# Queries of four elements before the attention, those of the other 28 inside it, in a gated cross-attention and expert layer

## The chip, the cores and the metric

The kernel runs on one core of one Trainium2 chip. Its engines are TensorE (PE in the profile, its weight loads PEld), VectorE (DVE), ScalarE (ACT), GpSimd (POOL) and SyncE (SP, which here only starts transfers). Each runs its own list of instructions in order and waits on semaphores for the others. The metric is the device time of one execution in microseconds (us), as the median of several runs; smaller is better.

## What is computed

There are 32 elements of 100 query rows (128 channels) and 1444 context rows (64 channels). The reference, cut to what matters:

```python
def attention(x, z, Wq, Wkv, Wo):          # x: 32x100x128 (normed), z: 32x1444x64, 16 heads of 8
    Q = (x @ Wq.T).reshape(B, xN, 16, 8)
    KV = (z @ Wkv.T).reshape(B, zN, 2, 16, 8)
    attn = softmax(einsum('bqhd,bkhd->bhqk', Q, KV[:, :, 0]) * 8 ** -0.5)
    return einsum('bhqk,bkhd->bqhd', attn, KV[:, :, 1]).reshape(B, xN, 128) @ Wo.T

x = x + tanh(g_xattn) * attention(layernorm(x), ctx_512, Wq, Wkv, Wo)
x = x + tanh(g_ffn) * experts(layernorm(x), wqkv, w1, w2)   # best 2 of 8 experts for each row
```

## The kernel before

**The attention of one element** has 12 steps m of two units each; a unit is one tile of at most 128 keys for half of the 16 heads. For each unit TensorE makes the scores (`scores`, four matmuls, L1377), ScalarE takes their exp out of PSUM into `probs` (`exps`, L762), and TensorE multiplies the result with v (`product`, L1391). In step m TensorE makes the scores of units 2m and 2m+1 and the products of 2m-2 and 2m-1. ScalarE makes the two exps of a step one right after the other.

**The maxima.** Softmax needs the greatest score of each row before its exps. So scores are made once more, coarsely, one element ahead: `make_scores` (L1276) makes 39 tiles per element out of `q_block` (q with zeros for all other heads, made by GpSimd in `block_q`, L578) and `k_hi`, and VectorE takes the maximum of each (`take_max`, L910). `join_max` and `part_max` make of them a row that goes into the stacked operand `q_stack` by a transfer.

**Operands in three parts.** q and k are held as sums of three bf16 numbers. For k of each element ScalarE copies `k_full` (L673) and `k_hi` (L682), GpSimd makes `k_mid`, `k_rest` and `k_lo` in twelve pieces (`part_k`, L589 to L594), and SyncE transfers the parts into `k_stack`. For q, ScalarE makes `q_full` and the first part (`take_q`), VectorE the other two (`split_q`, L885 to L887), and SyncE transfers them into `q_stack`.

**The order around the change** is written out by hand. Small work is named by a kind, an element or group, and a number: `s` one tile of coarse scores, `k` and `v` half of an element's keys or values, `m` the transposition of the maxima, `o` the transposition of the sums, `z` the transposition of the divided heads (ScalarE copies the result as `o_norm`, L723), `y` the output projection, `n` and `r` the transposed second norm and the routing products of a group of elements (copies `x_turned`, L730, and `mixed`), `c` the counts. `schedule` puts each at a step m of an element and there in a place a, b or c: TensorE does "a" after the scores of unit 2m, "b" after those of 2m+1, "c" after the two products. ScalarE and VectorE go through the same list. `schedule` also gives VectorE small steps (`then`), which follow the work of a step. All uses of PSUM of these kinds go round three banks in this order (`lay_out`); a use waits on TensorE until the earlier one of its bank has been copied or reduced (`freed`). `FIRST` is what comes before the first step of element 0.

**The head.** x comes in four transfers of eight elements. VectorE takes the statistics of all 32 (`statistics`, L890), mean and reciprocal root for all of them (`norm`, with ScalarE's square root), and then eight chunks of four elements go through normalisation (`norm_chunk`, L877), four transposes (`turn_chunk`, L1237), a copy into `xt` (L646), one matmul with Wq for 400 rows (`make_q`, L1245), `take_q` and `split_q`. `xt` lies in the space of `probs`. Only then do TensorE and VectorE go through `FIRST[2:]`. GpSimd fills `q_stack`, `maxes`, `v_ones` and a strip of `k_stack` with constants, and waits for all constants before the first `part_k`.

After the attention come the sorting of rows by expert, the expert stage and the addition.

## Time and profile before

| what | before |
|---|---|
| median of three runs | 1421.04 us (1418.22 to 1421.8) |
| the profiled execution | 1424.66 us |
| its span, first to last instruction | 1422.8 us |
| TensorE busy in the span | 1246.7 us (88%) |
| VectorE busy | 998.8 us (70%) |
| ScalarE busy | 859.8 us (60%) |
| GpSimd busy | 572.9 us (40%) |

The page gives sums over the whole span. Since the kernel has a head, an attention stage and an expert stage with different limits, the windows view, which gives the busy time of each engine in any stretch, says more, and the timelines show what stands next to what. In a timeline an entry is start, duration, engine, line and operation, "x2" is two instructions in one entry, and square brackets hold the engine's idle time before it with what ended it. Durations of matmuls end at a modelled point, so those of neighbours overlap.

### The profile page before, as it was taken

Reading aid. Unit: us, or ns where it says so; the run is one execution under the profiler, and the core shown is the slowest. Engines: PE = TensorE matmul, PEld = TensorE weight load, DVE = VectorE, ACT = ScalarE, POOL = GpSimd, SP = SyncE. Lnnn points to the kernel's source line nnn. Section 1 sums busy time; section 2 is a strip of 40 time slices with the busy share of each in tenths; the row PEclk is TensorE's granted clock in tenths of the full one; section 3 lists DMA queues with packets and bytes.
Section 4 is the critical chain, followed back from the end, with each engine's and each line's share of the span. In section 5 each row is a group of like instructions: output and inputs, shape, how many; then the busy total and the mean of one; then the engine's idle time right before and its main releaser. Section 6 shows DMA issues by size and latency. Waiting matters only on the chain.

```text
span 1422.8 us, 33598 instructions
## 1 busy us (share of the span) xinstructions
PE 1246.7 (88%) x12768; PEld 748.5 (53%) x12768; DVE 998.8 (70%) x2282; ACT 859.8 (60%) x1460; POOL 572.9 (40%) x576
## 2 busy tenths in 40 slices
PE   2689999999998999999999999998999999179991
PEld 1235555555555555555555555555555556157871
DVE  5967777777777767777777777777777782524443
ACT  2227777666766667667666666676667668035440
POOL 5133444433643254336433643364336403524441
PEclk9759999999999999999999999999999999579996
DMA  4436676656666556566656665666666652312215
GB/s 106 50 48 81 84 88 85 85 76 80 92 82 78 71 79 87 74 81 88 88 74 78 89 88 73 86 84 85 77 80 93 84 66 103 85 46 56 59 54 148
DMA packets 94528, 114.26 MB, mean 80 GB/s; under 512 B 38388, under 2 KB 63604, under 8 KB 94242
## 3 DMA queue, kind: packets, MB, share of 16 engines
q1 hardware_dynamic: 88962, 103.96, 52.5%
q0 software_dynamic: 5408, 8.15, 2.5%
q8 instruction: 104, 1.70, 0.6%
q14 instruction: 54, 0.44, 0.1%
HBM read 25.57 MB, written 10.30 MB: 25 GB/s over the span
## 4 chain that ended last, share of the span: by engine, by line
PE 74%; DVE 10%; issue 6%; ACT 4%; DMA 2%; POOL 2%; SPq 1%; ACTq 0%; POOLq 0%; DVEq 0%
PE ps L1391 20%; PE ps L1276 18%; PE ps L1377 17%; DVE maxes L910 5%; PE ps L1443 4%; PE ps L1265 4%; PE ps L1254 4%; PE ps L1454 2%; ACT probs L762 2%; POOL sorted_rows L565 2%; PE ps L1463 1%; SPq L529 1%; DMA xs<-in_x 1%; DMA expert_out<-v_ones,t_dest 1%; DVE xn L877 1%
## 5 line engine op out<-in xcount | busy, mean ns | idle before, releaser
L910 DVE TENSOR_REDUCE maxes<-ps 128x1 f32<-128x482 f32 (+3 forms) x1248 | 754.5, 650 | 200.9 <-PE ps L1276 194.7
L762 ACT ACTIVATE probs<-ps 128x800 f32<-128x800 f32 (+1 forms) x768 | 612.6, 839 | 203.7 <-PE ps L1377 200.0
L1276 PE MATMUL ps<-k_hi,q_block 128*128 128x482 bf16 (+3 forms) x1248 | 412.8, 382 | 47.3 <-ACT o_norm L723 28.8
L1377 PE MATMUL ps<-q_stack,k_stack 98*128 98x200 bf16 (+1 forms) x3072 | 359.7, 251 | 4.1 <-issue 3.4
L1391 PE MATMUL ps<-probs,v_ones 128*32 128x200 f32 x6144 | 343.5, 340 | 4.3 <-issue 4.3
L1377 PEld LDWEIGHTS ps<-q_stack,k_stack 98*128 98x128 bf16 (+1 forms) x3072 | 269.4, 101 | 97.7 <-issue 47.5
L589 POOL TENSOR_TENSOR k_mid<-k_full,k_hi 128x361 bf16<-128x361 f32 x128 | 112.2, 877 | 506.8 <-ACT k_hi L682 496.5
L1391 PEld LDWEIGHTS ps<-probs,v_ones 128*32 128x32 f32 x6144 | 161.0, 109 | 151.7 <-issue 77.3
L1276 PEld LDWEIGHTS ps<-k_hi,q_block 128*128 128x128 bf16 (+1 forms) x1248 | 110.1, 99 | 204.1 <-DVE maxes L910 81.9
L594 POOL TENSOR_TENSOR k_lo<-k_rest,k_mid 128x361 bf16<-128x361 f32 x128 | 112.9, 882 | 10.0
L673 ACT ACTIVATE k_full<-ps 128x361 f32<-128x361 f32 (+1 forms) x88 | 50.9, 607 | 104.2 <-PE ps L1254 80.5
L591 POOL TENSOR_TENSOR k_rest<-k_full,k_hi 128x361 f32<-128x361 f32 x128 | 111.9, 874 | 0.0
L578 POOL TENSOR_TENSOR q_block<-q_part,hmask 128x1600 bf16<-128x1600 bf16 x32 | 91.9, 2872 | 22.3 <-PE ps L1276 18.5
L565 POOL DMA_INDIRECT sorted_rows<-choice,place x64 | 64.0, 1000 | 77.1 <-DVE place L1120 50.3
L695 ACT ACTIVATE v_ones<-ps 128x256 f32<-128x256 f32 (+1 forms) x128 | 50.3, 435 | 68.5 <-PE ps L1265 68.5
L565 POOL DMA_INDIRECT expert_out<-v_ones,t_dest x57 | 55.2, 968 | 90.0 <-DVE v_ones L1215 87.7
L1443 PE MATMUL ps<-k_stack,v_ones 128*128 x228 | 79.3, 472 | 0.0
L1254 PE MATMUL ps<-ctx,wk 64*128 64x361 f32 x256 | 59.0, 535 | 13.2 <-DMA ctx<-in_ctx_t 7.5
L1265 PE MATMUL ps<-wv,ctx 64*128 64x128 f32 (+1 forms) x768 | 61.9, 293 | 4.9 <-DVE maxes L910 1.8
L1265 PEld LDWEIGHTS ps<-wv,ctx 64*128 64x128 f32 (+1 forms) x768 | 48.7, 185 | 26.2 <-DVE maxes L910 22.9
L1210 DVE TENSOR_TENSOR v_ones<-v_ones,ps 128x352 f32<-128x352 f32 x57 | 29.7, 521 | 36.8 <-ACT v_ones L830 36.6
L1454 PEld LDWEIGHTS ps<-k_stack,v_ones 128*128 128x128 f32 x342 | 46.4, 191 | 16.4 <-issue 6.5
(143 smaller groups left out, 833.9 us busy)
## 6 DMA issues: line engine op xcount, KB each, us to landing
k_stack<-k_hi SPq DMA_DIRECT2D x96, 361.0 KB, 8.7
k_stack<-k_mid SPq DMA_DIRECT2D x64, 361.0 KB, 14.6
ctx<-in_ctx_t SPq DMA_DIRECT2D x64, 180.5 KB, 3.4
k_stack<-k_lo SPq DMA_DIRECT2D x32, 361.0 KB, 17.5
q_stack<-q_part SPq DMA_DIRECT2D x384, 12.5 KB
v_ones<-sorted_rows SPq DMA_DIRECT2D x57, 65.0 KB
k_stack<-expert_out SPq DMA_DIRECT2D x16, 200.0 KB
k_stack<-in_w_t SPq DMA_DIRECT2D x1, 2816.0 KB, 10.5
```

What stands on the lines that cost most here:

```text
L565: pool.indirect_dma_start(dst, bass.IndirectOffsetOnAxis(ap=where, axis=0), src, None) \
L589: pool.tensor_tensor(k_mid[:, par, of], k_full[:, of], k_hi[:, par, of], ALU.subtract) \
L591: pool.tensor_tensor(k_rest[:, of], k_full[:, of], k_hi[:, par, of], ALU.subtract) \
L594: pool.tensor_tensor(k_lo[:, par, of], k_rest[:, of], k_mid[:, par, of], ALU.subtract) \
L762: act.activation(probs[0:r, u % 4, :].rearrange("p (a n) -> p a n", a=2), ps[0:r, 2 * (u % 2):2 * (u % 2) + 2, 0:CT], ACT.Exp).then_inc(ex ...
L910: dve.tensor_reduce(maxes[0:r, b % 2, t, c:c + 1], ps[0:r, BANKS["s", b, n][0], 0:CH[c]], AX.X, ALU.max).then_inc(sm_taken, 1)
L1254: mm = pe.matmul(ps[:, banks[h], 0:QUARTER], wk[half, :], ctx[half, b % 2, c * QUARTER:(c + 1) * QUARTER], start=True, stop=True)
L1265: mm = pe.matmul(ps[0:r, banks[h], at_:at_ + D], ctx[rows, b % 2, t * 128:t * 128 + r], wv[rows, :], start=True, stop=True)
L1276: pe.matmul(ps[0:r, BANKS["s", b, n][0], 0:CH[c]], rows, k_hi[:, b % 2, CO[c]:CO[c] + CH[c]], start=True, stop=True).then_inc(sm_made, 1)
L1377: mm = pe.matmul(ps[0:r, 2 * (u % 2) + n // 2, (n % 2) * PW:(n % 2 + 1) * PW], k_stack[0:KROWS, i % 2, hp, at_:at_ + r], q_stack[0:KROWS, ...
L1391: mm = pe.matmul(ps[32 * n:32 * n + 32, OB, half * PW:(half + 1) * PW], v_ones[:, i % 2, t, 4 * half + n, :], probs[:, u % 4, n * PW:(n + ...
L1443: mm = pe.matmul(ps[:, 2 * par + n, 0:F], t_x[:, par, :], w1[:, bass.ds(e * (2 * F) + n * F, F)], start=True, stop=True)
```

## The change

The head now takes the statistics and norm of elements 0 to 3 alone (`first_norm`, in nine steps) and the chunk of q of these four. The transposes and the matmul of a chunk become kinds of their own, `x` and `q`, that go round the three banks: chunk 1 in elements 1 and 2, chunks 2 to 7 in elements 3, 7, 11, 15, 19 and 23. The statistics of the other 28 elements are small steps of element 0, their norm small steps of element 1, and `split_q` is three steps.

The reciprocal root is a power on GpSimd in place of ScalarE's square root and VectorE's reciprocal. x comes as one transfer of four elements and one of 28; the weights of the head are started from ScalarE's queue, and the head mask has a semaphore of its own. Three fills move from GpSimd to VectorE. GpSimd makes `q_block` of element 0 before its k pieces. The transposition of element 0's maxima goes ahead of k of element 1. SyncE waits for the split of a chunk at the first element of it. `take_q` makes the first part before `q_full`; `xt` is a tile of its own.

In the attention ScalarE handles the uses of place "a" between the two exps of a step, and no longer after both.

```diff
+        if i == 0:
+            for m in range(KT):
+                then(0, m, 0, *(f"i{b}" for b in range(CB + m * 7 // 3, CB + (m + 1) * 7 // 3)))
+        if i == 1:
+            then(1, 0, 1, "h1", "h2", "h3")
+            then(1, 1, 1, "h4", "h5")
+            then(1, 8, 1, "h6", "h7")
+            then(1, 9, 1, "h8", "h9")
+            then(1, 10, 1, "x")
+            put(2, 0, "a", ("x", 1, 0))
+            put(2, 1, "a", ("q", 1, 0))
+            then(2, 2, 1, "s1", "s2", "s3")
+        if i % CB == CB - 1 and (i + 5) // CB < NCH:
+            c = (i + 5) // CB
+            then(i, 0, c, "x")
+            put(i, 2, "a", ("x", c, 0))
+            put(i, 4, "a", ("q", c, 0))
+            for m in (8, 9, 10):
+                then(i, m, c, f"s{m - 7}")
...
-FIRST = [("k", 0, n) for n in (0, 1)] + [("s", 0, n) for n in range(SM)] + [("k", 1, 0), ("k", 1, 1)] \
-    + [("m", 0, 0)] + [("s", 1, n) for n in range(4)] + [("v", 0, 0), ("v", 0, 1)] \
+FIRST = [("k", 0, 0), ("k", 0, 1), ("x", 0, 0), ("q", 0, 0)] + [("s", 0, n) for n in range(SM)] + [("m", 0, 0)] \
+    + [("k", 1, 0), ("k", 1, 1)] + [("s", 1, n) for n in range(4)] + [("v", 0, 0), ("v", 0, 1)] \
     + [("s", 1, n) for n in range(4, AHEAD)]
...
+            def load_x(first, last, done):
+                sp.dma_start(xs[:, first * D:last * D].rearrange("q (b d) -> q b d", d=D),
+                             x[first:last].rearrange("b q d -> q b d")).then_inc(done, DMA)
+
+            load_x(0, CB, x_in[0])
+            load_ctx(0)
+            sp.dma_start(hmask[:], head_mask).then_inc(mask_in, DMA)
             load_ctx(1)
-            for dst, src in ((hmask[:], head_mask), (wv[0:L, :], wv_t), (wv[L:2 * L, :], wv_t), (wo[:], wo_t),
-                             (wr[:], wr_t), (rnk[:], rank), (packed[:], pack)):
+            load_x(CB, B, x_in[1])
+            for dst, src in ((wv[0:L, :], wv_t), (wv[L:2 * L, :], wv_t), (wo[:], wo_t), (wr[:], wr_t), (rnk[:], rank),
+                             (packed[:], pack)):
...
-                if b == 0:
-                    sp.wait_ge(q_split, 1)
+                if b % CB == 0:
+                    sp.wait_ge(q_split, b // CB + 1)
...
-            pool.memset(q_stack[:], 0.0).then_inc(cleared, 1)
-            pool.memset(maxes[:], 0.0).then_inc(cleared, 1)
+            pool.memset(minus_half[:], -0.5).then_inc(cleared, 1)
             pool.memset(v_ones[:, :, :, :, 2 * HD:32], 1.0).then_inc(cleared, 1)
...
+            def first_root(n, first, last):
+
+                pool.wait_ge(v_asks, n + 1)
+                pool.tensor_tensor(tmp[:, 0, first:last], tmp[:, 2, first:last],
+                                   minus_half[:].to_broadcast([NQ, last - first]), ALU.pow).then_inc(a_step, 1)
...
-            pool.wait_ge(const_in, DMA * 9)
-            pool.wait_ge(cleared, 8)
-            part_k(0, 0)
+            first_root(0, 0, CB)
+            pool.wait_ge(mask_in, DMA)
             pool.wait_ge(q_scaled, 1)
             block_q(0, 0)
+            part_k(0, 0)
             block_q(1, 1)
             part_k(1, 1)
-            pool.wait_ge(q_scaled, NCH)
+            pool.wait_ge(const_in, DMA * 8)
 
             for i in range(B):
+                if i == 1:
+                    first_root(1, CB, B)
                 if i + 2 < B:
+                    if (i + 2) % CB == 0:
+                        pool.wait_ge(q_scaled, (i + 2) // CB + 1)
                     pool.wait_ge(sm_made, (i + 1) * SM)
                     block_q(i + 2, i % 2)
                     part_k(i + 2, i % 2)
...
-            def root():
-                act.wait_ge(v_asks, 1)
-                act.activation(tmp[:, 3, :], tmp[:, 2, :], ACT.Sqrt).then_inc(a_step, 1)
+            for dst, src in ((wk[0:L, :], wk_t), (wk[L:2 * L, :], wk_t), (idn[:], ident), (wq[:], wq_t)):
+                act.dma_start(dst, src).then_inc(first_in, DMA)
 
             def take_xt(c):
                 act.wait_ge(xn_turned, c + 1)
-                act.activation(xt[:, c * CT:(c + 1) * CT], ps[:, c % 2, 0:CT], ACT.Copy).then_inc(xt_ready, 1)
+                if c >= 1:
+                    act.wait_ge(q_made, c)
+                act.activation(xt[:], ps[:, BANKS["x", c, 0][0], 0:CT], ACT.Copy).then_inc(xt_ready, 1)
 
...
-            take_first(FIRST[:2])
-            root()
-            for c in range(NCH):
-                take_xt(c)
-                if c >= 1:
-                    take_q(c - 1)
-            take_q(NCH - 1)
-            act.wait_ge(const_in, DMA * 9)
+            take_first(FIRST[:4])
+            act.wait_ge(const_in, DMA * 8)
             act.activation(g_tanh[:], g_in[:], ACT.Tanh).then_inc(tanh_done, 1)
-            act.wait_ge(cleared, 8)
-            take_first(FIRST[2:])
+            act.wait_ge(cleared, 6)
+            take_first(FIRST[4:])
...
                     exps(i, 2 * m)
-                    for b, c in late:
-                        high_k(b, c)
-                    late = []
+                    while late:
+                        high_k(*late.pop(0))
+                    for use in PLAN.get((i, m, "a"), ()):
+                        take(*use)
                     exps(i, 2 * m + 1)
                     if m == 0 and i >= 1:
                         copy_o(i - 1)
...
+                    for pos in "bc":
+                        for use in PLAN.get((i, m, pos), ()):
+                            take(*use)
...
+            dve.memset(q_stack[:], 0.0).then_inc(zeroed, 1)
+            dve.memset(k_stack[PROWS:KROWS, 0, 0, :], 1.0).then_inc(zeroed, 1)
+            dve.memset(maxes[:], 0.0).then_inc(zeroed, 1)
...
+            def first_norm(n, first, last):
+
+                of = slice(first, last)
...
+                v = [tmp[:, k, of] for k in range(4)]
+                if n == 1:
+                    dve.wait_ge(stats_ready, last)
+                    done(dve.tensor_tensor(v[0], mean0, mean1, ALU.add))
+                    done(dve.tensor_tensor(v[1], mean0, mean1, ALU.subtract))
...
+                elif n == 6:
+                    dve.wait_ge(a_step, 1 if first == 0 else 2)
+                    done(dve.tensor_tensor(v[1], v[0], v[0], ALU.mult))
...
-            for n, done in enumerate(x_in):
-                dve.wait_ge(done, DMA)
-                for b in range(n * B // 4, (n + 1) * B // 4):
-                    statistics(b)
-            norm()
-            for c in range(NCH):
-                norm_chunk(c)
-                if c >= 2:
-                    split_q(c - 2)
-            split_q(NCH - 2)
-            split_q(NCH - 1)
+            dve.wait_ge(x_in[0], DMA)
+            for b in range(CB):
+                statistics(b)
+            for n in range(1, 10):
+                first_norm(n, 0, CB)
+            norm_chunk(0)
...
+                if name[0] == "i":
+                    if name == f"i{CB}":
+                        dve.wait_ge(x_in[1], DMA)
+                    statistics(int(name[1:]))
+                elif name[0] == "h":
+                    first_norm(int(name[1:]), CB, B)
+                elif name[0] == "x":
+                    norm_chunk(g)
+                elif name[0] == "s":
+                    split_q(g, int(name[1:]))
...
-            dve.wait_ge(const_in, DMA * 9)
-            step(dve.tensor_copy(run[:], const("region")))
-            dve.wait_ge(cleared, 8)
-            dve.wait_ge(tanh_done, 1)
+            dve.wait_ge(zeroed, 3)
             for use in FIRST:
                 take(*use)
+                if use == ("s", 0, 12):
+                    for n in (1, 2, 3):
+                        split_q(0, n)
+            dve.wait_ge(const_in, DMA * 8)
+            step(dve.tensor_copy(run[:], const("region")))
+            dve.wait_ge(tanh_done, 1)
...
                 pe.wait_ge(xt_ready, c + 1)
-                if c >= 2:
-                    pe.wait_ge(q_scaled, c - 1)
-                pe.matmul(ps[:, 2 + c % 2, 0:CT], wq[:], xt[:, c * CT:(c + 1) * CT], start=True, stop=True) \
-                    .then_inc(q_made, 1)
+                pe.matmul(ps[:, BANKS["q", c, 0][0], 0:CT], wq[:], xt[:], start=True, stop=True).then_inc(q_made, 1)
...
-            for use in FIRST[:2]:
-                make(use)
-            for c in range(NCH):
-                turn_chunk(c)
-                if c >= 1:
-                    make_q(c - 1)
-            make_q(NCH - 1)
-            pe.wait_ge(const_in, DMA * 9)
-            for use in FIRST[2:]:
+            for use in FIRST:
+                if use == ("v", 0, 0):
+                    pe.wait_ge(const_in, DMA * 8)
                 make(use)
```

## Rows read from the trace of the kernel before

**Rows 1.** TensorE's timeline in the head: start us, us, engine, line, op, xcount [idle before].
```profile
27.65 0.93 PE L1237 MATMUL ps<-idn,xn 100*128 100x100 f32 x4 [16.16 <-DVE xn L877]
...
31.24 1.58 PE L1245 MATMUL ps<-probs,wq 128*128 128x400 f32 x2
...
47.54 0.57 PE L1237 MATMUL ps<-idn,xn 100*128 100x100 f32 x4 [1.18 <-DVE xn L877]
47.95 0.86 PE L1245 MATMUL ps<-probs,wq 128*128 128x400 f32 x2
...
84.90 0.39 PE L1281 MATMUL ps<-idn,neg_max 128*13 128x128 f32 x1
...
98.60 0.87 PE L1377 MATMUL ps<-q_stack,k_stack 98*128 98x200 bf16 x4
```

**Rows 2.** VectorE's timeline in the head.
```profile
5.09 1.65 DVE L890 BATCH_NORM_STATS2 stats<-xs 100x6 f32<-100x128 f32 x8 [5.09 <-DMA xs<-in_x]
...
19.28 0.19 DVE L860 TENSOR_TENSOR tmp<-tmp 100x32 f32<-100x32 f32 x1
...
34.40 2.90 DVE L886 CAST q_part<-q_rest 128x400 bf16<-128x400 f32 x1
...
42.89 1.11 DVE L877 TENSOR_SCALAR xn<-xs,mean,rstd 100x128 f32<-100x128 f32 x4
...
45.88 0.57 DVE L887 TENSOR_TENSOR q_part<-q_rest,q_part 128x400 bf16<-128x400 f32 x1
...
59.12 22.15 DVE L910 TENSOR_REDUCE maxes<-ps 128x1 f32<-128x482 f32 x39
```

**Rows 3.** Windows: stretch, length, busy us of each engine, clock, DMA share, GB/s.
```profile
50.00:60.00 10.00, 6.96 (x18) 3.39 (x18) 7.89 (x20) 5.19 (x10) 0.00 (x0) 0.67 0.15 15
...
99.50:130.80 31.30, 31.30 (x345) 18.22 (x344) 23.79 (x42) 23.32 (x33) 13.05 (x13) 0.98 0.60 71
...
198.00:231.40 33.40, 32.34 (x368) 18.98 (x367) 25.29 (x48) 23.89 (x36) 13.04 (x13) 1.00 0.66 84
265.00:301.90 36.90, 34.20 (x380) 19.88 (x378) 28.06 (x61) 24.84 (x41) 13.06 (x13) 1.00 0.59 77
301.90:336.70 34.80, 32.92 (x369) 19.00 (x369) 28.95 (x66) 24.01 (x38) 13.10 (x13) 1.00 0.63 80
```

**Rows 4.** TensorE's waits: who waited <- for whom, us in total, times, longest.
```profile
PE ps L1276 <- ACT o_norm L723: 28.8, 30, 1.0
...
PE ps L1276 <- ACT x_turned L730: 8.6, 7, 1.2
```

**Rows 5.** TensorE's timeline in element 8.
```profile
376.29 0.25 PE L1293 MATMUL ps<-idn,o_head 100*128 100x100 f32 x1
...
378.26 0.38 PE L1276 MATMUL ps<-k_hi,q_block 128*128 128x482 bf16 x1 [0.96 <-ACT o_norm L723]
```

**Rows 6.** ScalarE's timeline in element 8.
```profile
376.49 1.56 ACT L762 ACTIVATE probs<-ps 128x800 f32<-128x800 f32 x2 [1.27 <-PE ps L1377]
377.94 0.26 ACT L723 ACTIVATE o_norm<-ps 128x100 f32<-128x100 f32 x1
380.31 0.83 ACT L673 ACTIVATE k_full<-ps 128x361 f32<-128x361 f32 x2 [2.10 <-PE ps L1254]
```

**Rows 7.** GpSimd's timeline in the head.
```profile
0.74 2.87 POOL L542 MEMSET q_stack<- 98x3328 bf16 x1 [0.29 <-POOLq L1527]
...
29.26 0.87 POOL L594 TENSOR_TENSOR k_lo<-k_rest,k_mid 128x361 bf16<-128x361 f32 x1
33.84 6.18 POOL L578 TENSOR_TENSOR q_block<-q_part,hmask 128x1600 bf16<-128x1600 bf16 x2 [3.71 <-ACT q_part L662]
```

**Rows 8.** Groups by shape, GpSimd's power: count | busy us, mean ns | idle before.
```profile
L561 POOL TENSOR_TENSOR ln<-ln,packed 100x4 f32<-100x4 f32 x7 | 7.3, 1047 | 54.0 <-DVE ln L990 54.0
```

**Rows 9.** ScalarE's timeline in the head, last copy of element 0's k.
```profile
12.40 0.81 ACT L682 ACTIVATE k_hi<-k_full 128x722 bf16<-128x722 f32 x1
```

**Rows 10.** ScalarE's timeline in element 5, a copy of 400 columns.
```profile
280.24 0.51 ACT L730 ACTIVATE x_turned<-ps 128x400 f32<-128x400 f32 x1
```

## What the change does to the time: the prediction

> **What bounds the kernel now.** I read the page first (busy slices, chain, costliest groups), then the timelines of all engines up to the first exp, then windows cut at the first exp of an element, then TensorE's waits and the timelines around them. There are three stretches: a head up to the first score matmul of the attention at 98.60 [rows 1], 32 elements of about 33 to 37 us, and an expert stage that this change doesn't touch.
>
> In the head one thing waits for another. VectorE takes all statistics and the norm, eight chunks of 400 query rows go through transpose, copy, q and split, and only then does VectorE take the 39 maxima of element 0: from 59.12, without a gap, in 22.15 us [rows 2]. From their end (81.27) to 98.60 pass 17.33 us.
>
> In the attention TensorE is the bound: busy 32.34 of 33.40 us in element 3, with VectorE at 25.29 and ScalarE at 23.89 [rows 3]. The microsecond that is missing is nearly all one wait, for the copy o_norm: 28.8 us in 30 elements; seven more waits, for x_turned, make 8.6 [rows 4]. In element 8 the transposed heads are there 0.25 us after 376.29 and TensorE has nothing left to do at 377.30 (378.26 less 0.96) [rows 5], but ScalarE makes two exps from 376.49 and starts o_norm only at 377.94 [rows 6].
>
> **The head.** Only chunk 0 stays in front of the scores. Step by step:
> - Three zero fills move to VectorE, ahead of its first work. No row shows one there. GpSimd filled the 3328 columns of q_stack in 2.87 us [rows 7]; in that proportion the 1444 of k_stack are an estimated 1.25, so VectorE is free at about 5.0, when x also lands (first statistics at 5.09 now [rows 2], with twice the bytes). From zero to twice this price, that is 0 to 3 us on the path; I take none.
> - The Trainium skill ("VectorE: DVE Perf Modes", section "Zero memsets can be issued as uint32 (trn2)") has a memset take one cycle per element whatever the type, and gives VectorE 0.96 GHz; by it the 4850 columns would be an estimated 5.05 us, not 4.1, and the sum 0.7 us later. No trace before shows a fill on VectorE.
> - Four statistics (8 take 1.65 [rows 2]) 0.82; eleven small steps at 0.19 and their handoff, say 0.25, 2.75; the power on GpSimd in place of ScalarE's square root 1.05 [rows 8] and two handoffs, 1.25; four normalisations 1.11 [rows 2]. Together 5.9, so 11.0.
> - Four transposes 0.93 [rows 1] lead to 12.0. ScalarE's copy stands behind both halves of k of element 0, whose last part now ends at 13.21 [rows 9]; with the weights issued from ScalarE's queue and half of x in front I take 12.5. Copy 0.51 [rows 10], q 1.58 [rows 1], two more copies 0.9: 15.4. q_block 2.87 (half of the pair of 6.18 [rows 7], less its overlap): 18.3, and the first maximum at 18.9 (17.5 to 20.5).
> - 39 maxima 22.15. Between them VectorE now splits q of chunk 0: three operations of up to 0.57 [rows 2]. GpSimd runs its twelve k pieces then. The cast that took 2.90 at 34.40 [rows 2] ended with GpSimd's q_block, so an operation can wait for GpSimd's; here one lasts 0.87 [rows 7]. So 1.5 to 4.1; I take 2.5, one and a bit waits. End of maxima: 43.6.
> - From there 17.33 as now, and the transposition of the maxima (0.39 [rows 1]) with its two handoffs now ahead of k of element 1 instead of inside it: 0 to 1.5, I take 1.1. First score at 62.0: **36.6 earlier** (32 to 40).
> - What must still hide: the k pieces of element 0 end at 30.13 now [rows 7] and at about 28.8 then (q_block 0 goes first), and their transfers have ended early in the stretch 50 to 60, whose DMA share is 0.15 [rows 3]. That is ten microseconds ahead of 62.0; each one later beyond that costs one. Transfers and constants behind them are earlier still.
>
> **Small results between two exps.** o_norm can start when the first exp ends (376.49 and half of 1.56 with the overlap: 377.24) and end at 377.50; TensorE goes on at 377.56 instead of 378.26. Saved 0.70, left 0.26: over 30 elements **21.0** (0 if another wait takes its place, 28.8 if all goes). The second exp of the pair is 0.26 later; after o_norm ScalarE is idle for 2.10 now [rows 6], which hides it. x_turned goes the same way, past one exp: 0.8 of 1.2, seven times, **5.6** (0 to 8.6).
>
> **Seven chunks inside the attention.** Per chunk:
> - TensorE: four transposes (0.57 to the modelled end) and q at 0.86 [rows 1], at the shorter of the two durations they had; without the pipeline's drain about 0.4 and 0.7. No tail hides this: TensorE is the bound.
> - The bank of q is freed when ScalarE has made an exp, k_hi and two copies (2.4 us after the scores), and TensorE stands at the third matmul behind it after about 1.6: a wait of 0.8. The same place costs 1.2 for x_turned now [rows 4]. Queued behind these copies is the second exp, which has the slack above.
> - VectorE: the four normalisations (1.11) stand ahead of the division at the start of the element, whose result TensorE needs soon: an estimated 0.6. The split, 1.5, stands three steps later, past q_block: 0.3.
> - Sum 2.9 (2.0 to 4.0), **20.3 for seven**. Nearest row: element 5 has four transposes, eight matmuls, a copy wait and 2.8 us more of VectorE, and lasts 36.90 where element 3 lasts 33.40 [rows 3].
>
> **Statistics and norm of the rest.** 28 statistics at 0.206 are 5.8 us of VectorE in element 0, which has 23.79 busy of 31.30 [rows 3]. Element 6 shows what such a load costs: 3.66 more than element 3, and 1.40 longer: 0.38 per us. So 2.2 (0 to 5.8). Eleven norm steps in element 1, 2.5 us: 1.0 (0 to 2.5). The power there puts GpSimd's q_block 3 behind element 1's start and q_block 4 behind q of chunk 1; both are needed eight steps later, so nothing. SP waits for the split of a chunk only in the next element: nothing.
>
> **Sum**: -36.6 - 21.0 - 5.6 + 20.3 + 2.2 + 1.0 = **-39.7**. The profiled execution took 1424.66 (span 1422.8 and 1.9 around it), so 1385.0 for it; the median of the three runs is 3.6 lower, 1421.04, which gives **1381**.
>
> **Rivals.**
> - *VectorE becomes the second bound.* With TensorE's waits gone, VectorE's additions are no longer covered: 4.0 per chunk, 4.0 in element 0, 2.5 in element 1, and a third of both copy gains lost: -36.6 - 18 + 34.5 = -20, **1401**. For it: element 6's extra. Against it: about 7 us idle per element. 0.17.
> - *The additions fall into gaps*: TensorE's own 1.1 per chunk, 1.4 for the rest, copy gains of 30: -36.6 - 30 + 9 = -58, **1363**. Against it: element 5 didn't hide its own. 0.12.
> - *The head doesn't shrink as said*: the first scores wait for the stacked k of element 0. If its transfers, which end at about 52 now, shared the engines with x's rest and the constants so long that they ended at 74, it would be **1393**. Against it: these others are through before the k pieces end. 0.05.
> - *Slower: ScalarE held up between two exps.* Each small copy now stands ahead of an exp. If the division is late, ScalarE waits for the transposed heads, the second exp with it, and TensorE for that exp. It decides once the heads come more than the 2.10 us of idle [rows 6] later than now. The head and chunks alone leave -13, so it needs over 0.4 us of net loss in each of 31 elements; at 1.0 each, 1421 - 13 + 31 = **1439**. Against it: the heads are ready 0.7 us before the first exp ends. 0.03. The Trainium skill ("TensorE: Matmul & The Clock Gate", section "Architectural detail: the array is 16× 32×32, not 1× 128×128") has ScalarE as a strict FIFO, which is this rival's ground; no row before shows an exp held up by a copy that waits.
>
> **How the numbers follow.** Forecast 0.62, rivals 0.17, 0.12, 0.05, 0.03, and 0.01 for no difference. The forecast's own terms reach from about 1370 to 1392; to leave out no more than two in ten the range runs from 1366 into the neighbours, to 1399. All cases but the last two lie over 0.3% (4 us) below 1421, and 0.3% is about what can be told from no change here: faster 0.96, same 0.01, slower 0.03.
>
> **What would show it.** First score matmul at 60 to 64; fills on VectorE ending by 6; the first maximum at about 19. TensorE's wait for o_norm about 8 us in sum instead of 28.8. Elements 3, 7, ... 23 longer by 2 to 4 than their like before, element 0 at 33 to 34. Wrong if the first scores wait for a DMA, if VectorE runs through an element without idle, or if exps wait behind o_norm.

## The result and the profile after

| | before | changed |
|---|---|---|
| median | 1421.42 us (1418.22 to 1422.28) | 1399.93 us (1396.67 to 1402.01) |
| ratio, 95% interval | | 0.9851 (0.9826 to 0.9875) |
| profiled execution (its span) | 1424.66 (1422.8) | 1400.43 (1398.6) |
| first score matmul | 98.60 | 63.71 |
| first exp of element 0 to first exp of element 31 | 1085.4 | 1097.9 |
| what follows | 238.0 | 236.1 |

It is faster by 21.5 us, about half of the 39.7 forecast, and one microsecond outside the range. The table's last three rows say where the rest went: the head gave 34.9 (forecast 36.6), but the attention, which should have become 3.1 shorter, became 12.5 longer.

The head, TensorE's timeline of the changed kernel (an entry is start, duration, what; in brackets the idle time ahead of it and what ended it):

```profile
13.66 1.67 PE L1315 MATMUL ps<-xt,wq 128*128 128x400 f32 x2 [1.39 <-ACT xt L678]
19.42 1.98 PE L1345 MATMUL ps<-k_hi,q_block 128*128 128x482 bf16 x4 [4.08 <-POOL q_block L605]
...
63.71 0.87 PE L1444 MATMUL ps<-q_stack,k_stack 98*128 98x200 bf16 x4
```

and VectorE's, which answers to [rows 2]:

```profile
1.16 1.45 DVE L892 MEMSET q_stack<- 98x1664 uint32 x1 [1.16 <-PEq L1594]
2.96 1.26 DVE L893 MEMSET k_stack<- 2x1444 bf16 x1 [0.36 <-issue]
...
20.09 7.45 DVE L979 TENSOR_REDUCE maxes<-ps 128x1 f32<-128x482 f32 x13 [10.72 <-PE ps L1345]
27.46 0.88 DVE L955 TENSOR_TENSOR q_rest<-q_full,q_part 128x400 f32<-128x400 f32 x1
28.38 0.92 DVE L958 CAST q_part<-q_rest 128x400 bf16<-128x400 f32 x1
29.33 1.12 DVE L961 TENSOR_TENSOR q_part<-q_rest,q_part 128x400 bf16<-128x400 f32 x1
30.38 14.79 DVE L979 TENSOR_REDUCE maxes<-ps 128x1 f32<-128x482 f32 x26
```

The chain is as forecast, with the first maximum 1.2 us late (20.09 for 18.9), the split of chunk 0 between the maxima at 2.9 us, and 18.5 us from the last maximum (45.17) to the first score.

The attention, by windows cut at first exps (window, length, then busy time and count of TensorE, its weight loads, VectorE, ScalarE and GpSimd; granted clock; DMA share; GB/s), of elements 0, 6, 11, 12 and 27:

```profile
64.60:97.30 32.70, 31.82 (x346) 18.31 (x345) 28.09 (x68) 23.43 (x36) 10.22 (x12) 1.00 0.59 71
282.30:321.40 39.10, 35.49 (x368) 20.20 (x368) 28.43 (x66) 24.01 (x38) 13.06 (x13) 0.91 0.58 71
463.90:501.80 37.90, 35.59 (x384) 20.80 (x383) 29.23 (x65) 25.15 (x40) 13.29 (x16) 1.00 0.60 75
501.80:534.70 32.90, 32.39 (x369) 19.00 (x367) 25.75 (x55) 23.88 (x36) 21.87 (x20) 1.00 0.68 93
1030.50:1064.50 34.00, 33.59 (x378) 20.08 (x377) 26.57 (x58) 23.97 (x37) 13.53 (x16) 1.00 0.67 83
```

Elements 12 (33.57 before) and 27 (34.72 before) became 0.7 shorter, as forecast. Element 11 carries a chunk; element 27 has the same place in the round of four without one, so a chunk costs 3.9 us and not 2.9. Element 6 carries no chunk, was 34.83 before [rows 3], and took 39.10 here, at a granted clock of 0.91. Elements 2, 4, 5 and 14 are longer in the same way. TensorE's waits tell what they have in common (engine and line that waits, who ended it, us in all, times, longest):

```profile
PE ps L1345 <- DVE maxes L979: 14.2, 21, 2.9
...
PE ps L1345 <- ACT o_norm L753: 5.5, 24, 0.2
PE ps L1345 <- issue: 5.2, 3, 3.0
...
PE ps L1444 <- issue: 4.6, 3, 2.6
PE ps L1458 <- issue: 4.6, 5, 1.9
...
PE ps L1345 <- ACT x_turned L760: 3.5, 7, 0.5
```

The wait for o_norm fell from 28.8 to 5.5, x_turned from 8.6 to 3.5 [rows 4]. The waits for VectorE's maxima grew: in the attention alone, with the smaller rows of the same end, they are 19.5 us where they were 6.5, and 9.0 of them stand in the six elements with a late chunk (3, 7, ... 23), where there were none. And near the top now stand waits that end in "issue": TensorE waited for nothing that the profile shows. The one of element 6, in TensorE's timeline:

```profile
299.25 0.38 PE L1345 MATMUL ps<-k_hi,q_block 128*128 128x480 bf16 x1
302.22 0.85 PE L1444 MATMUL ps<-q_stack,k_stack 98*128 98x200 bf16 x4 [2.59 <-issue]
```

and in windows around it:

```profile
282.00:299.00 17.00, 15.98 (x177) 9.03 (x174) 14.47 (x34) 12.90 (x19) 5.23 (x7) 1.00 1.06 128
299.70:302.20 2.50, 0.00 (x0) 0.00 (x0) 1.00 (x3) 0.00 (x0) 2.42 (x4) 0.90 0.90 75
302.30:312.20 9.90, 9.90 (x78) 5.44 (x78) 5.31 (x12) 4.70 (x7) 4.61 (x4) 0.69 0.06 10
312.30:319.00 6.70, 6.70 (x88) 4.20 (x88) 5.99 (x16) 4.15 (x7) 0.00 (x0) 1.00 0.02 3
```

The pause comes at the end of the element's k_stack transfers (DMA share 1.06 ahead of it), nothing runs on TensorE in it, and in the 9.9 us behind it the granted clock is 0.69, a mean of the levels 2.4 and 1.2 GHz. From the start of the first of these 78 matmuls to the end of their stretch pass 10.2 us; the same 78 take 7.4 in the kernel in pairs (further below), where element 6 has no pause. So this pause is paid twice: 2.6 us idle, and some 2.5 us of slower work. Not every pause is: six in this trace are longer than 1 us, and four of them have a stretch at 1.2 GHz behind them; the other two, of 1.69 and 1.42 us, have none.

### The profile page after: what moved, and what is told of

Same layout as the page of the kernel before. It is cut to its first block, busy times and chain, and to the rows that moved or that the text cites. A ratio compares the mean times of both kernels' runs of the same rounds, so it can differ in the third digit from the quotient of the medians.

```text
span 1398.6 us, 33624 instructions
## 1 busy us (share of the span) xinstructions
PE 1249.7 (89%) x12768; PEld 746.7 (53%) x12768; DVE 986.4 (71%) x2295; ACT 856.3 (61%) x1453; POOL 574.3 (41%) x576
## 4 chain that ended last, share of the span: by engine, by line
PE 70%; DVE 16%; issue 5%; ACT 3%; POOL 2%; DMA 2%; SPq 1%; ACTq 0%; POOLq 0%; DVEq 0%
PE ps L1458 18%; PE ps L1345 16%; PE ps L1444 16%; DVE maxes L979 12%; PE ps L1510 5%; PE ps L1334 4%; PE ps L1323 4%; PE ps L1521 3%; POOL sorted_rows L592 2%; PE ps L1530 1%; SPq L554 1%; ACT probs L792 1%; DVE stats L964 1%; DVE xs L1020 1%; PE ps L1391 1%
## 5 line engine op out<-in xcount | busy, mean ns | idle before, releaser
L1334 PEld LDWEIGHTS ps<-wv,ctx 64*128 64x128 f32 (+1 forms) x768 | 48.7, 184 | 29.2 <-DVE maxes L979 25.5
L1284 DVE TENSOR_TENSOR v_ones<-v_ones,ps 128x352 f32<-128x352 f32 x57 | 29.7, 521 | 36.3 <-ACT v_ones L869 36.2
L588 POOL TENSOR_TENSOR ln<-ln,packed 100x4 f32<-100x4 f32 (+2 forms) x9 | 8.7, 970 | 112.7 <-DVE ln L1051 112.6
## 6 DMA issues: line engine op xcount, KB each, us to landing
k_stack<-k_lo SPq DMA_DIRECT2D x32, 361.0 KB, 17.6
q_stack<-q_part SPq DMA_DIRECT2D x384, 12.5 KB
k_stack<-in_w_t SPq DMA_DIRECT2D x1, 2816.0 KB, 10.7
```

What stands on the lines that cost most here:

```text
L1334: mm = pe.matmul(ps[0:r, banks[h], at_:at_ + D], ctx[rows, b % 2, t * 128:t * 128 + r], wv[rows, :], start=True, stop=True)
```

## The experiments

**Theory P**, made after the result: the missing time is, for the greater part, these pauses. They come when TensorE's own instructions arrive late, because their fetch stands behind the six transfers that each element has queued; which elements are hit depends on where the fetches fall, and so on every instruction ahead. The rest is a chunk price of 3.9. **Rival V**: VectorE, with 28 to 29 of 38 us in the chunk elements, has become a second bound. **Rival C**: small results between the exps save less than forecast, or their gain doesn't add to the head's.

### The two halves of the change

The kernel before, with the small results between the two exps and nothing else (shortened; ScalarE's branches by kind become a function `take`):

```diff
                 for m in range(KT):
                     ...
+                    for use in PLAN.get((i, m, "a"), ()):
+                        take(*use)
                     exps(i, 2 * m + 1)
                     ...
-                    for pos in "abc":
+                    for pos in "bc":
```

> One part alone: the kernel before, with ScalarE taking the results of place a between the two exps of a step, and nothing else of the change. Theory A (the copy waits were a cost of their own): TensorE's wait for o_norm falls from 28.8 to about 6 us, plain elements (12, 20, 28) go from 33.6 to 32.9, those with the second norm's transposes from 36.9 to 35.4; 27 us less in all, about 1394. Rival B (another wait takes the place): under 8 us less, over 1413.

Measured: 1398.97 us (1395.13 to 1403.45), ratio 0.9834 (0.9813 to 0.9855). TensorE's waits in it:

```profile
PE ps L1396 <- issue: 9.8, 6, 3.2
...
PE ps L1281 <- ACT o_norm L723: 6.9, 30, 0.2
...
PE ps L1382 <- issue: 3.8, 4, 1.2
...
PE ps L1281 <- ACT x_turned L730: 3.5, 7, 0.5
```

The two copy waits shrank by 27.0 in sum, the whole by 22: this kernel has pauses too (its elements 9 to 11 last 37.67, 39.81 and 38.71).

The changed kernel, with the small results after both exps again:

```diff
-                    for use in PLAN.get((i, m, "a"), ()):
-                        take(*use)
                     exps(i, 2 * m + 1)
...
-                    for pos in "bc":
+                    for pos in "abc":
```

> The changed kernel with ScalarE taking the results of place a after both exps again, as before. Theory A: plain elements back at 33.6, o_norm wait back at about 29 us, and the copies of x and q of the seven chunks each wait for one exp more (0.5 to 0.8): 27 + 5 to 9 us more than the changed kernel, 1432 to 1436. Rival B: within 8 us of 1400.

Measured: 1423.01 us (1418.46 to 1425.47), ratio 1.001 (0.9997 to 1.0023). Its TensorE waits:

```profile
PE ps L1343 <- ACT o_norm L753: 29.5, 30, 1.1
...
PE ps L1343 <- ACT x_turned L760: 8.6, 7, 1.2
PE ps L1343 <- ACT q_full L698: 7.9, 6, 1.3
```

All three waits are back, and a chunk element now lasts 39.9 us instead of 38.0, so that the head's gain is used up. The time came out 9 or more below what was expected: its waits that end in "issue" make 2.6 us, where the kernel without the head's change had 13.6 in the rows above. So totals of single kernels can't be subtracted from one another here to a few microseconds; elements without a pause can.

### Do the pauses move, and with what do they vanish?

128 more instructions (64 small matmuls and their weight loads) in TensorE's list, in the head where it waits for q_block anyway; all else unchanged:

```diff
                 make(use)
+                if use == ("q", 0, 0):
+                    pe.wait_ge(mask_in, DMA)
+                    for _ in range(64):
+                        pe.matmul(ps[0:16, 0, 0:16], hmask[:], hmask[:], start=True, stop=True)
```

> The changed kernel with 64 small extra matmuls (128 instructions) on TensorE in the head, after q of chunk 0, where it waits for q_block for 4 us anyway; their result is overwritten. Everything behind them stands 128 instructions later in TensorE's list. Theory P (about 10 us of what the attention lacks are pauses of TensorE in which only the fetch of its own instructions can be late, and they depend on where a fetch falls): the pauses that end in issue move to other elements than 2 to 6 and 14, their sum is no longer 12 us, and the time moves by more than 3 us either way beside 0 to 4 us in the head. Theory C (the chunks and VectorE's load alone made the loss): elements as in the changed kernel, 1400 to 1404.

Measured: 1397.56 us (1394.12 to 1398.08), ratio 0.9826 (0.9806 to 0.9847). Windows of its elements 6 and 22:

```profile
272.60:306.70 34.10, 32.95 (x368) 18.95 (x368) 28.89 (x66) 24.06 (x39) 13.10 (x13) 1.00 0.67 86
...
837.40:874.70 37.30, 34.44 (x369) 19.66 (x368) 28.91 (x66) 24.08 (x38) 13.06 (x13) 0.95 0.61 75
```

Element 6 is back at 34.1 and full clock, and so are 4, 5 and 14; in their place 20, 22, 26, 27, 29 and 30 have pauses. Not the work of an element decides, then, but the position in the list of instructions. The expected move of the time by over 3 us did not come: it is 2.4 lower, and the waits that end in "issue" make about 14 us in place of 15.

The next two cut every k_stack transfer from element 2 on to 16 of 1444 columns, in the changed kernel and in the one before, which leaves out part of the computation: later elements use the k of elements 0 and 1.

```diff
-                    sp.dma_start(k_stack[s * 2 * HD:(s + 1) * 2 * HD, par, :, :], src).then_inc(k_in[par], DMA)
+                    cols = NK if b < 2 else 16
+                    sp.dma_start(k_stack[s * 2 * HD:(s + 1) * 2 * HD, par, :, 0:cols], src[:, 0:cols]) \
+                        .then_inc(k_in[par], DMA)
```

> The changed kernel, but from element 2 on each of the six transfers into the stacked k moves 16 of 1444 columns, so that the scores are made with the k of elements 0 and 1 (this part of the computation is left out). The DMA engines are then nearly idle in the attention. Theory P (pauses while instruction fetches stand behind these transfers): TensorE's issue waits in elements 2 to 31 fall below 2 us, the granted clock stays at 1.00, elements 4, 5, 6 and 14 come down to 32.9, 35.4, 34.1 and 34.1, and the time to about 1380; the elements with a chunk stay at 37 to 38. Theory C: no element changes by more than 0.5, 1396 to 1400.

> The kernel before with the same cut: from element 2 on each of the six transfers into the stacked k moves 16 of 1444 columns (the scores of later elements are made with the k of elements 0 and 1; that part is left out). Theory P: the pauses of the kernel before (elements 10 and 11 are 4 us longer than their like, others up to 1.6, some 13 us in all) go away too, 1406 to 1410; the changed kernel without pauses (1375) is then 31 to 35 us faster, nearer the forecast of 40 than the 21 measured. Theory C: 1419 to 1422.

Measured: 1375.31 us (1374.98 to 1377.18), ratio 0.9681 (0.9664 to 0.9697), for the changed kernel with the cut; 1410.27 us (1408.91 to 1412.08), ratio 0.9937 (0.9916 to 0.9959), for the one before with it. Element 6 of the former:

```profile
270.40:304.40 34.00, 32.86 (x368) 18.97 (x368) 28.77 (x66) 24.02 (x38) 13.05 (x13) 1.00 0.08 17
```

With the transfers the pauses are gone, in both kernels, and element 6 has a clock of 1.00. The changed kernel came out some 5 us lower than expected, as the pauses cost more than I had put them at. From the first exp of element 0 to that of element 31 the kernel before with the cut takes 1071.9, so pauses cost it 13.5 us of 1085.4. Chunk elements stay at 38.0, so those are no matter of transfers.

### All transfers, but few at a time

If depth of the queue is what matters, the same bytes started two at a time should do as well. One line in the list of SyncE, in the changed kernel and in the one before; and three at a time in the changed one (`if s == 3`):

```diff
+                    if s in (2, 4):
+                        sp.wait_ge(k_in[par], (b // 2 * K_COPIES + s) * DMA)
                     sp.dma_start(k_stack[s * 2 * HD:(s + 1) * 2 * HD, par, :, :], src).then_inc(k_in[par], DMA)
```

> The changed kernel with the six transfers of an element into the stacked k started two at a time, the next two when these have landed, so that at most a third of the bytes is queued ahead of an instruction fetch. If the depth of the queue makes the pauses: issue waits in the attention fall below 4 us and the time to 1380 to 1388. If it is that the engines are busy at all: pauses of the same size, perhaps at other elements, 1394 to 1406.

> The kernel before with the paired transfers alone. If the depth of the queue behind an instruction fetch makes the pauses, they go away here too: elements as in the run of before with the cut transfers (33.6, 36.9, 34.8, 34.7 throughout), 1407 to 1411. If the pairs helped the changed kernel in another way (an earlier operand, say): 1418 to 1422, pauses at elements 10 and 11 as before.

> The changed kernel with the six transfers started three at a time. If what counts is how many bytes are queued ahead of a fetch, some pauses come back: between 1377 and 1395, issue waits of 1 to 10 us. If any gap in the transfers lets a fetch through in time: 1374 to 1378 as with pairs. If only pairs are short enough: 1394 to 1404.

Measured: 1376.33 us (1374.55 to 1376.99), ratio 0.9698 (0.9674 to 0.9722), changed and in pairs; 1410.39 us (1408.81 to 1411.17), 0.9918 (0.9894 to 0.9943), before and in pairs; 1377.19 us (1375.16 to 1377.96), 0.9682 (0.9658 to 0.9706), changed and in threes. None of the three has a wait that ends in "issue"; the first is nearly 4 us below the expected 1380 to 1388. Element 6 of the changed kernel in pairs, and element 11:

```profile
270.20:304.20 34.00, 32.85 (x368) 18.93 (x368) 28.80 (x66) 24.01 (x38) 13.09 (x13) 1.00 0.61 82
444.50:482.50 38.00, 35.70 (x385) 20.86 (x383) 29.34 (x65) 25.19 (x40) 13.31 (x16) 1.00 0.55 76
```

The issues of the transfers in the changed kernel (tiles, queue, count, KB each, median us from issue to landing), and then in pairs:

```profile
k_stack<-k_hi SPq DMA_DIRECT2D x96, 361.0 KB, 8.7
...
k_stack<-k_lo SPq DMA_DIRECT2D x32, 361.0 KB, 17.6
```

```profile
k_stack<-k_hi SPq DMA_DIRECT2D x96, 361.0 KB, 6.3
...
k_stack<-k_lo SPq DMA_DIRECT2D x32, 361.0 KB, 7.9
```

The last of six took 17.6 us to land, most of it in line; in pairs the medians are under 8. The records of packets show what else the DMA engines carry: 104 fetches of 16 KB. That is one for each 256 of TensorE's 26,644 instructions, so I take them for the fetches of its sequencer, the part that reads its list. For each I counted how many instructions TensorE had started when the fetch began, less 256 for each fetch before it: a measure of how late the fetch is. Over the 81 to 83 fetches between 130 and 1109 us:

```
kernel                     median   latest   at 400 or more
before                        232      434   5
changed                       233      443   7
before, small results between 237      449   6
changed, 128 more instr.      244      428   5
changed, transfers cut        196      271   0
changed, in pairs             216      331   0
changed, in threes            221      332   0
before, in pairs              210      307   0
```

In the changed kernel the longest time between two starts of TensorE, from 0.5 us ahead of the beginning of such a late fetch to 4.5 us behind it, is 3.22, 1.93, 2.25, 1.76, 2.96, 2.30 and 0.68 us for the seven; around fetches under 380 none is longer than 0.73. The fetch of the pause shown above began at 298.8, at the count of 443, and took 1.7 us; TensorE started again 1.7 us after its end, and what fills that time the records do not show. In pairs the fetches take no less time themselves (0.8% of the engines' time in the attention stage against 0.7%); they begin earlier.

The Trainium skill ("Runtime: NRT & Kernel Launch", section "Instruction fetch mechanics") has the same blocks of 16 KiB or 256 instructions, with the cost of a crossing "mostly hidden". The count of fetches agrees; hidden the cost was with up to three transfers in line, and with six not always.

The half change once more, now without pauses, that is small results between the exps on the kernel before in pairs:

> The kernel before with the paired transfers and with ScalarE taking the results of place a between the two exps, nothing else: what the order on ScalarE gives with the pauses out of the way on both sides. From the elements: 31 times 0.73 and seven times 0.75 more, 28 us less than 1410, that is 1380 to 1384. If the pauses had hidden or given part of it: over 1388 or under 1378.

Measured: 1381.24 us (1380.29 to 1384.15), ratio 0.9745 (0.9718 to 0.9772), 29.2 below the kernel before in pairs. Rival C falls: up to the first exp of element 31 the copies saved 26.7 of this, what the forecast gave them (26.6).

### Other places for a chunk

VectorE's normalisation stood in front of the division at the start of element 11, and TensorE waited behind it. So I moved the parts of a chunk to steps in which VectorE seemed idle:

```diff
-            then(i, 0, c, "x")
-            put(i, 2, "a", ("x", c, 0))
-            put(i, 4, "a", ("q", c, 0))
-            for m in (8, 9, 10):
-                then(i, m, c, f"s{m - 7}")
+            then(i, 3, c, "x")
+            put(i, 7, "a", ("x", c, 0))
+            put(i, 10, "a", ("q", c, 0))
+            then(i + 1, 2, c, "s1", "s2")
+            then(i + 1, 10, c, "s3")
```

> The changed kernel with chunks 2 to 7 at other places: VectorE's normalisation in step 3 (where VectorE is idle for 1.2 us) and not in step 0, the transposes in step 7, q in step 10 where only two matmuls and no third follow it before the products, and the split in steps 2 and 10 of the next element, where VectorE is idle for 1.6 and 1.4 us. Theory A (a chunk's 3.9 us are mostly VectorE's load at a tight place and the wait for q's bank): elements 7, 11, 15, 19, 23 fall from 38.0 to between 35.0 and 36.0, 12 to 16 us less in all apart from the pauses, which may change by 10 either way: 1375 to 1398. Rival B (the 3.9 us are TensorE's own work): elements stay above 37.5 and the time within the pauses of 1400.

> The same places for the chunks, with the transfers into the stacked k cut from element 2 on as in the run of the changed kernel with this cut (k of elements 0 and 1 used later), so that no pauses stand between the two. Theory A: 12 to 16 us less than 1375, that is 1359 to 1363. Rival B: 1371 to 1376.

Measured: 1409.9 us (1408.65 to 1412.15), ratio 0.9936 (0.9912 to 0.996); and with the transfers cut as above 1392.38 us (1391.73 to 1393.48), ratio 0.9817 (0.9793 to 0.9841), 17 above the changed kernel with the same cut. I had expected less time, and it was more. VectorE in element 11 of the latter, then GpSimd, then TensorE:

```profile
461.41 0.66 DVE L981 TENSOR_REDUCE maxes<-ps 128x1 f32<-128x482 f32 x1 [0.80 <-PE ps L1347]
461.99 3.45 DVE L948 TENSOR_SCALAR xn<-xs,mean,rstd 100x128 f32<-100x128 f32 x4
```

```profile
464.49 0.87 POOL L623 TENSOR_TENSOR k_lo<-k_rest,k_mid 128x361 bf16<-128x361 f32 x1
```

```profile
466.83 0.38 PE L1347 MATMUL ps<-k_hi,q_block 128*128 128x480 bf16 x1 [2.82 <-DVE maxes L981]
```

The four normalisations take 3.45 us instead of 1.11, beside GpSimd's k pieces, of which four stand in this time at 0.9 us each; the maxima come late, and TensorE waits 2.82 for a bank. The Trainium skill ("SBUF — State Buffer", section "Who interferes with whom") has VectorE's tensor_scalar, in its 2-port modes, and GpSimd exclude each other for whole instructions. The trace agrees: the 2.34 us lost are between two and three of GpSimd's pieces.

So the normalisation went to step 10 of the element ahead, where GpSimd has no pieces, with transfers in pairs and the other parts as above:

```diff
-            then(i, 3, c, "x")
+            then(i - 1, 10, c, "x")
```

> The changed kernel with the paired transfers and with chunks 2 to 7 at places where VectorE and GpSimd both stand idle: the normalisation in step 10 of the element before (not in step 3, where GpSimd's k pieces made it last 3.45 us instead of 1.11), the transposes in step 7, q in step 10, the split in steps 2 and 10 of the element after. Theory A (the chunk's 3.9 us are VectorE's load at tight places and the wait for q's bank): elements 7, 11, 15, 19, 23 fall from 38.0 to 35 or 35.7, and the time from 1376 to 1360 to 1366. Rival B (TensorE's own work is most of it): elements above 37, above 1372.

Measured: **1363.32 us** (1362.83 to 1364.97), ratio 0.9592 (0.9572 to 0.9612). In it chunks 1 to 7 are normalised in 0.34 us per operation again, where the kernel shown above has a median of 0.91. Its elements 11, 13 and 27:

```profile
440.20:475.30 35.10, 34.70 (x385) 20.79 (x384) 26.75 (x59) 25.29 (x40) 14.29 (x16) 1.00 0.61 86
508.20:544.50 36.30, 34.30 (x380) 20.05 (x380) 28.74 (x61) 24.99 (x39) 13.11 (x13) 1.00 0.55 73
...
993.70:1027.70 34.00, 33.59 (x378) 20.05 (x377) 26.59 (x58) 23.98 (x37) 13.53 (x16) 1.00 0.61 83
```

A chunk element now lasts 35.1 against 34.0 without a chunk, which is TensorE's own 1.1. Elements such as 13 last 36.3 instead of 35.4. Over six chunks that is 6 x 2.9 less 6 x 0.9, or 12 of the 13 us between this kernel and the changed one in pairs. It is the fastest of all, 36.6 us below the changed kernel, and so Rival V falls as the bound: the same VectorE work in other steps costs half (1.1 and 0.9, for 3.9). What elements such as 13 wait for is the same thing once more. The last operation of the split, at the end of element 12, runs beside GpSimd's q_block and takes 3.36 us (0.55 to 0.58 in the other places), and TensorE waits for the maxima behind it:

```profile
504.84 3.36 DVE L963 TENSOR_TENSOR q_part<-q_rest,q_part 128x400 bf16<-128x400 f32 x1
504.91 2.85 POOL L607 TENSOR_TENSOR q_block<-q_part,hmask 128x1600 bf16<-128x1600 bf16 x1
508.82 0.38 PE L1347 MATMUL ps<-k_hi,q_block 128*128 128x482 bf16 x1 [0.69 <-DVE maxes L981]
```

All six such chunks have it, at 3.30 to 3.36 us. So step 10 is a bad place for this operation, and another one should save most of 6 x 0.9; that was not run.

## Why the prediction was half right

**The head held** in sum: 34.9 for 36.6. The weights' earlier issue was to bring the copy of x forward to 12.5; it started at 13.03, as k's last copy of element 0 still ended at 13.13 (13.21 before [rows 9]). With handoffs of 0.15 each to q, to GpSimd and to the first coarse scores, which the sum had left out, that made the first maximum 1.2 late. The split's price, 2.5 between bounds of 1.5 and 4.1, was 2.9, and the fills took 2.8 us, for the estimates of 4.1 and 5.05; they ended at 4.4 and delayed nothing, as the copy of x waited for ScalarE. The k pieces and their transfers stayed hidden: the first scores waited for no DMA.

**The small results held.** Plain elements lost 0.70 to 0.73, those with x_turned 1.45, as forecast; o_norm's wait is 5.5 for the 8 expected. No exp was held up behind o_norm, x_turned or a chunk's copies, before none of which ScalarE was idle. In element 11 it went from exp (471.22) to o_norm to the chunk's `xt` to the next exp:

```profile
471.96 0.25 ACT L753 ACTIVATE o_norm<-ps 128x100 f32<-128x100 f32 x1
472.09 0.51 ACT L678 ACTIVATE xt<-ps 128x400 f32<-128x400 f32 x1
472.47 0.86 ACT L792 ACTIVATE probs<-ps 128x800 f32<-128x800 f32 x1
```

Only before copies of `mixed` was it idle, as in element 5:

```profile
266.64 0.25 ACT L767 ACTIVATE mixed<-ps 100x96 f32<-100x96 f32 x1 [0.46 <-PE ps L1379]
```

Such a `mixed` did hold up the exp behind it, seven times by up to 0.46 us, 3 us in all. The rival on the slower side started from late heads, and found none.

**Statistics and norm steps**: the changed kernel in pairs against the half change in pairs, element 0 lost 1.2 to them (2.2 forecast) and element 1 1.4 (1.0).

**The chunk was undersized**, 2.9 for 3.9; its five terms add up to 2.8 besides. By steps of element 11 against element 27: the normalisation ahead of the division cost 1.0 (forecast 0.6), transposes 0.4 (0.4), q with its bank 1.8 (0.7 and 0.8), the split 0.8 (0.3), as TensorE waited for maxima behind it. Chunk 1, spread over two elements, cost 1.6. Together, by the same two kernels in pairs, the chunks cost 25.2 for 20.3. Without pauses the attention became 1.8 longer (1073.7 for 1071.9) where the sum had 3.1 shorter; these 4.9 are the chunks, as the smaller terms nearly cancel, and a third of the 15.5 by which the spans missed the sum (-24.2 for -39.7).

**The step that failed** is the one that took the rest of TensorE's time in the attention as it stood: "the microsecond that is missing is nearly all one wait". [Rows 4] show the copies; the same view of before has three rows ending in "issue", with 9.0 us:

```profile
PE ps L1391 <- issue: 4.3, 2, 2.2
PE ps L1377 <- issue: 3.4, 4, 1.3
...
PE ps L1265 <- issue: 1.3, 1, 1.3
```

I passed over them, and so the sum put the change of such pauses at nothing, without a reason. With the lowered clock behind some of them they cost 13.5 us before and 24.2 in the changed kernel (1097.9 less 1073.7). The difference, 10.7, is the greater part of the miss of 15.5; the head's 1.7 and the tail's -1.9 cancel. Without pauses in either kernel the change takes 1410.39 to 1376.33, -34.1: the sum of -39.7 was a sum for a kernel without pauses, and was off there by the chunks.

**The rival "VectorE becomes the second bound"** named 1401, nearly the time that came, by another way: elements without a chunk are 0.7 shorter, which its lost copy gains exclude, and VectorE had idle time in all. That its number fits is no support for it. In small it was there: the waits for maxima that came with the chunks are 1.2 to 1.6 us in each of the six elements, a part of their 3.9.

What stays open: that the number of transfers in line makes the pauses is shown by the runs; that it does so by late fetches is argued from their times. Why a fetch begins late is seen only from outside (it does with six transfers in line and not with three), since the trace has no record of when the sequencer asked for it. And whether the pauses of a given edit fall well or badly couldn't have been told from the profile of before.

## What to carry to other kernels

Keep few large transfers in line at a time when TensorE runs long straight code: starting six in pairs cost two waits on SyncE, which only starts transfers, and was worth 24 us here and 11 in the kernel before. Where pauses that end in "issue" are in a trace, judge an edit by elements without one, or take the pauses out of both kernels first; the totals alone mix an edit with its luck. And place VectorE's elementwise side work where GpSimd is idle too, and behind what TensorE waits for, not just where VectorE has time.

## What the runs showed of the hardware that I had not expected

- Six transfers of 361 KB in line, and TensorE stands still for up to 3 us with nothing to wait for that the profile shows, around fetches that began late; the 9.9 us behind 2.59 us of such idle time were granted 0.69.
- VectorE filled 1664 uint32 columns in 1.45 us and 1444 bf16 columns in 1.26, both 1.15 columns per ns. The Trainium skill ("VectorE: DVE Perf Modes", section "Zero memsets can be issued as uint32 (trn2)") has half as many elements in that form, and the row for q_stack shows it: 3328 columns as 1664. At its one element per cycle of 0.96 GHz they would be an estimated 1.73 and 1.50 us; the measured durations decide. The prediction's 5.05 had left out this form.
- Four normalisations take 1.11 us alone and 3.45 beside GpSimd's pieces, the split of chunk 0 2.9 us in three operations that took up to 0.58 each where GpSimd was idle.
